# A Mamba block over 48 phases: softplus per unit, convolution and norm further ahead, middle tap on ScalarE

## The diff under test

Softplus, dt*u and its transposes go unit by unit (D0 to D5, U0 to U5 in the tables), each D 16 phases before its unit's first scan, with buffers of two or three units in place of whole directions. Convolution, x_proj and B/C move to other phases, with xc and xdbl doubled; the first norm of a block is made two blocks ahead. The middle tap of the convolution goes from VectorE to ScalarE. After each GELU or SiLU, ScalarE loads a table that holds both Exp and Ln. The opening and the end use the same phase loop (blocks -1 and 8). The core of the diff:

```diff
+PRE = {
+    "D2": ((0,), 1), "X1a": ((1,), 2), "X1b": ((2,), 3), "U1": ((3,), 4), "H0": ((4, 5), (6, 7)),
+    "D3": ((8,), 9), "U2": ((11,), 12), "H1": ((12, 13), (14, 15)),
+    "D4": ((16,), 17), "U3": ((19,), 20), "H2": ((20, 21), (22, 23)),
+    "D5": ((24,), 25), "U4": ((27,), 28), "XP": ((28, 29, 30), 31),
+    "D0": ((32,), 33), "U5": ((35,), 36), "Y0": ((36, 37), 38),
+    "D1": ((40,), 41), "U0": ((43,), 44), "Y1": ((45, 46), 47),
+}
+POST = {
+    "Z1": ((0, 1), 2), "BTB": ((2,), (3, 4)), "Y2": ((5, 5), 6), "Z2": ((6, 7), 8), "OUTP0": ((9, 10), 11),
...
+EXP_AFTER, LN_AFTER, SOFT_AFTER = 2, 4, (5, 6, 7, 8)
+STATS_AT, POWER_AT, NORMALISE_AT = 36, 38, 39
...
-        xc = sb("xc", [128, 2, CH, COLS])
+        xc = sb("xc", [128, 2, 2, CH, COLS])
...
-        dt = sb("dt", [128, 2, CH, COLS])
-        dtu = sb("dtu", [128, CH, COLS])
-        dtuT = sb("dtuT", [128, 2, PARTS, INNER])
+        dt = sb("dt", [128, 3, COLS])
+        dtu = sb("dtu", [128, 2, COLS])
+        dtuT = sb("dtuT", [128, 2, PARTS, 128])
+        one_e = sb("one_e", [128, 2, COLS])
+        log_e = sb("log_e", [128, 2, COLS])
...
+            def middle_tap(k, c):
+                at_least(act, *full(k, f"H{c}"))
+                at_least(act, "conv_ready", (CONVS - 1) * (CH * k + c))
+                a(padded(mid[:, :]), padded(ps[:, 6, 0:PER * WIDE])[:, :, MARGIN:MARGIN + L], ACT.Identity,
+                  scale=taps[:, c, TAPS - 1:TAPS], bias=chan[:, 0, c:c + 1]).then_inc(S["mid_ready"], 1)
+            def exp_tables():
+                nc.scalar.preload_act_table_set("natural_log_exp_and_others")
...
-            def soft(kk, dr):
...
-                a(dtu[:, :, :], dtu[:, :, :], ACT.Exp, scale=-1.0).then_inc(S["soft_e"], 1)
...
-                a(one_e[:, :, :], dtu[:, :, :], ACT.Identity, bias=1.0).then_inc(S["soft_o"], 1)
-                a(gl[:, :, :], dtu[:, :, :], ACT.Ln, bias=1.0)
...
-                a(one_e[:, :, :], one_e[:, :, :], ACT.Identity, bias=-1.0).then_inc(S["soft_l"], 1)
+            def soft_exp(k, j):
+                U = UNITS * k + j
+                at_least(act, *free(k, f"D{j}"))
+                a(dtu[:, U % 2, :], dtu[:, U % 2, :], ACT.Exp, scale=-1.0).then_inc(S["soft_e"], 1)
+            def soft_log(k, j):
+                U = UNITS * k + j
+                act.wait_ge(S["soft_e"], U + 1)
+                at_least(act, "dt_ready", U - 1)
+                w, e = one_e[:, U % 2, :], dtu[:, U % 2, :]
+                a(w, e, ACT.Identity, bias=1.0).then_inc(S["soft_o"], 1)
+                a(log_e[:, U % 2, :], e, ACT.Ln, bias=1.0)
+                act.wait_ge(S["soft_o"], U + 1)
+                a(w, w, ACT.Identity, bias=-1.0).then_inc(S["soft_l"], 1)
...
                 if i == 0:
-                    ins = v.tensor_scalar(padded(mid[:, :]), x[:, :, MARGIN:MARGIN + L], taps[:, c, TAPS - 1:TAPS],
-                                          chan[:, 0, c:c + 1], ALU.mult, ALU.add)
...
+                    at_least(dve, *full(kk, f"H{c}"))
+                    dve.wait_ge(S["mid_ready"], CH * kk + c + 1)
...
             stats(0)
-            for c in range(CH):
-                for i in range(CONVS):
-                    conv(0, c, i)
-            diagonals(0, 0, range(PARTS))
+            stats(1)
             dve.wait_ge(S["emb_hi"], 16 * (NSEQ - FIRST))
             mask_text(FIRST, NSEQ)
```

More of the change, by code:

```diff
@@ L65 @@
[L65 to L73, removed]
@@ new lines, with off, uses @@
+BY_DVE = ("H0", "H1", "H2", "BTB", "BTF", "Y0", "Y1", "Y2", "OUTP0", "OUTP1", "FC2_0", "FC2_1", "FFF_OUT0", "FFF_OUT1")
+def off(name):
+    return 1 if name in NEXT else -1 if name in BEFORE else 0
+def uses(table):
+    return [(k + off(n), n) for k in range(-1, BLOCKS + 1) for n in table if 0 <= k + off(n) < BLOCKS
+            and (0 <= k < BLOCKS or off(n))]
+PRE_USES, POST_USES = uses(PRE), uses(POST)
+PRE_COUNT, POST_COUNT = ({u: i for i, u in enumerate(us)} for us in (PRE_USES, POST_USES))
@@ new lines, in listed, with softs @@
+def listed(table, what):
+    out = {}
+    for n, use in table.items():
+        steps = use[what] if isinstance(use[what], tuple) else (use[what],)
+        for i, q in enumerate(steps):
+            out.setdefault(q, []).append((n, i))
+    return out
+PRE_PE, PRE_TAKE, POST_PE, POST_TAKE = listed(PRE, 0), listed(PRE, 1), listed(POST, 0), listed(POST, 1)
+CONV_OPS = ((0, 1, 2), (3, 4, 5))
+CONVS = 6
+def softs(after):
+    out = {}
+    for j in range(UNITS):
+        q = PRE[f"D{j}"][0][0]
+        for i, a in enumerate(after):
+            run, at = divmod(q + a, PHASES)
+            out.setdefault(at, []).append((j, i, off(f"D{j}") - run))
+    return out
@@ L204, in at_least, with bank_of, before, full @@
                 eng.wait_ge(S[name], value)
[L206 to L212, removed]
+        def bank_of(n):
+            return 6 if n in PRE else 7
+        def before(k, n):
+            return (PRE_COUNT if n in PRE else POST_COUNT)[(k, n)]
+        def full(k, n):
+            return ("pre_full" if n in PRE else "post_full", before(k, n) + 1 if k >= 0 else 0)
+        def free(k, n):
+            return ("pre_free" if n in PRE else "post_free", before(k, n) + 1 if k >= 0 else 0)
+        def is_free(n):
+            return S["pre_free" if n in PRE else "post_free"]
+        def there(k, n):
+            return (k + off(n), n) in (PRE_COUNT if n in PRE else POST_COUNT) and (0 <= k < BLOCKS or off(n) != 0)
         def tile(k, t):
@@ L467, in _ @@
                 rows(b)
[L468 to L499, removed]
@@ L500, in _ @@
-            product(BLOCKS * PHASES - 1)
-            last = BLOCKS - 1
-            add_bias(last)
-            post_power(last, 0)
-            add_rows(last)
-            post_power(last, 1)
-            for part in range(3):
-                walk(last, part)
+            for k in range(-1, BLOCKS + 1):
+                for q in range(PHASES):
+                    if 0 < k * PHASES + q <= BLOCKS * PHASES:
+                        product(k * PHASES + q - 1)
+                    for j, step, ahead in SOFTS.get(q, ()):
+                        if 0 <= k + ahead < BLOCKS:
+                            soft(k + ahead, j, step)
+                    if q == POWER_AT and 0 < k + 2 < BLOCKS:
+                        ln_power(k + 2)
+                    if k > 0:
+                        if q == NORM0_AT[1]:
+                            post_power(k - 1, 0)
+                        if q == NORM1_AT[1]:
+                            post_power(k - 1, 1)
+                        if q == BIAS_AT:
+                            add_bias(k - 1)
+                        if q == RESID_AT:
+                            add_rows(k - 1)
+                        if q in WALK_AT:
+                            walk(k - 1, WALK_AT.index(q))
@@ new lines, in take @@
+            def take(k, n):
+                at_least(act, *full(k, n))
+                done = is_free(n)
+                if n in ("X1a", "X1b"):
+                    half = ("X1a", "X1b").index(n)
+                    at_least(act, "x1_zero", 1)
+                    a(padded(x1T[:, k % 2, half, :])[:, :, MARGIN:MARGIN + L],
+                      pre_bank[0:HALF, :].rearrange("p (b l) -> p b l", b=PER), ACT.Identity,
+                      scale=gains[:, 0, half:half + 1], bias=gains[:, 1, half:half + 1]).then_inc(done, 1)
+                elif n in ("Z0", "Z1", "Z2"):
+                    c = int(n[1])
+                    at_least(act, *free(k - 1, f"Y{c}"))
+                    a(gate[:, c, :], ps[:, bank_of(n), 0:COLS], ACT.Identity).then_inc(done, 1)
+                elif n == "XP":
+                    at_least(act, "c_written", 128 * (k - 1))
+                    a(natural(xdbl[:, k % 2, :]), by_part(pre_bank[0:64 + XD, :]), ACT.Identity).then_inc(done, 1)
+                elif n[0] == "D":
+                    j = int(n[1])
+                    U, c = UNITS * k + j, j % CH
+                    at_least(act, "dtu_ready", U - 2)
+                    at_least(act, *full((U - 2) // UNITS, f"U{(U - 2) % UNITS}"))
+                    a(dt[:, U % 3, :], pre_bank, ACT.Relu, bias=chan[:, 1, c:c + 1])
+                    a(dtu[:, U % 2, :], pre_bank, ACT.Abs, bias=chan[:, 1, c:c + 1]).then_inc(done, 1)
+                elif n[0] == "U":
+                    U = UNITS * k + int(n[1])
+                    at_least(act, "filled", PAIRS * (U - 1))
+                    a(dtuT[:, U % 2, :, :], pre_bank.rearrange("p (j x) -> p j x", x=128), ACT.Identity).then_inc(done, 1)
+                elif n in ("NORM_T0", "NORM_T1"):
+                    half = int(n[-1])
+                    a(pT[:, half, :], post_bank[0:HALF, :], ACT.Identity, scale=gains[:, 2, half:half + 1],
+                      bias=gains[:, 3, half:half + 1]).then_inc(done, 1)
+                elif n[:3] == "FC1":
+                    c = int(n[-1])
+                    at_least(act, *full(k - 1, "FC2_1"))
```

(200 more changed lines are left out.)

339 lines of the change are left out of this document (77 added, 262 removed), and 4 rows, old and new, of the table POST.

## The program it belongs to

```python
xc = silu(causal_conv1d(xh, conv_w, conv_b))          # 4 taps, in either direction
x_dbl = einsum('bld,ed->ble', xc, x_proj_w)
dt_r, Bm, C = x_dbl[..., :12], x_dbl[..., 12:28], x_dbl[..., 28:]
dt = softplus(einsum('blr,dr->bld', dt_r, dt_proj_w) + dt_proj_b)
# scan over l, for 384 channels d and 16 states n
h = exp(dt * A) * h + (dt * u) * Bm
y = einsum('bdn,bn->bd', h, C)
y = (y + u * Dskip) * silu(z)
# twice (forward, backward), summed, then out_proj, norm, fc1, gelu, fc2, norm, tree layer
```

## Where the time went without the edit

| | before |
|---|---|
| median of three runs | 1397.67 us (1397.41 to 1399.32) |
| profiled execution: own time, span | 1399.18 us, 1397.4 us |
| TensorE busy | 1126.7 us (81%) |
| VectorE busy | 906.0 us (65%) |
| ScalarE busy | 821.2 us (59%) |
| GpSimd busy | 1005.0 us (72%) |
| TensorE granted clock, mean | 0.896 |

### Profiler output for the unedited kernel

The page is one execution under the profiler, slowest core; times in us unless marked ns, Lnnn a source line. Parts: engine busy times, 40 slices in busy tenths (PEclk is TensorE's granted clock), DMA queues, the critical chain, the costliest instruction groups (busy, mean ns, idle before and its releaser), DMA issues.

```text
span 1397.4 us, 24176 instructions
## 1 busy us (share of the span) xinstructions
PE 1126.7 (81%) x9544; PEld 624.4 (45%) x9544; DVE 906.0 (65%) x910; ACT 821.2 (59%) x1409; POOL 1005.0 (72%) x909
## 2 busy tenths in 40 slices
PE   2434988898889897898889897898889897899964
PEld 2212544454545454454545454454545454455523
DVE  6232886677566876677566876677566876587710
ACT  0046567746765577656765577656765577657421
POOL 0535878976689658986699668985699668987911
PEclk9655999999899998999899998999899998999975
DMA  6040020202011110202021110202021110202000
GB/s 195 12 123 3 1 92 2 91 2 91 3 68 33 51 43 10 91 1 91 2 69 33 53 41 12 89 1 91 2 69 32 56 38 13 89 11 82 1 9 9
DMA packets 32187, 63.02 MB, mean 45 GB/s; under 512 B 6429, under 2 KB 14730, under 8 KB 31946
## 3 DMA queue, kind: packets, MB, share of 16 engines
q1 hardware_dynamic: 30794, 59.89, 13.0%
q0 software_dynamic: 1280, 1.58, 0.8%
HBM read 58.71 MB, written 2.75 MB: 44 GB/s over the span
## 4 chain that ended last, share of the span: by engine, by line
PE 42%; POOL 21%; DVE 13%; ACT 13%; issue 10%; DMA 1%; SPq 0%; DVEq 0%; POOLq 0%; ACTq 0%
PE ps L814 11%; PE ps L828 10%; POOL hring L454 10%; DVE hring L1004 6%; PE ps L748 4%; PE ps L705 3%; ACT decay L598 3%; PE ps L780 3%; DVE xc L993 2%; PE ps L721 2%; POOL dt L382 2%; POOL gl L379 2%; DVE diagB L968 2%; PE ps L717 2%; POOL one_e L376 2%
## 5 line engine op out<-in xcount | busy, mean ns | idle before, releaser
L1004 DVE TENSOR_TENSOR_SCAN hring<-decay,ps 128x768 f32<-128x768 f32 x384 | 663.3, 1746 | 320.9 <-PE ps L814 283.1
L454 POOL TENSOR_TENSOR hring<-hring,crep 128x768 f32<-128x768 f32 x384 | 693.1, 1817 | 193.4 <-DVE hring L1004 191.6
L814 PE MATMUL ps<-diagB,dtuT 64*128 64x128 f32 x4608 | 390.0, 299 | 58.8 <-DVE hring L1004 58.7
L598 ACT ACTIVATE decay<-dt,a_neg 128x382 f32<-128x382 f32 x768 | 415.9, 607 | 32.0 <-DVE hring L1004 31.1
L814 PEld LDWEIGHTS ps<-diagB,dtuT 64*128 64x128 f32 x4608 | 313.4, 196 | 226.2 <-DVE hring L1004 117.1
L828 PE MATMUL ps<-hring,ident 64*64 64x384 f32 x3072 | 345.6, 522 | 5.0 <-ACT yhalf L612 4.7
L612 ACT ACTIVATE yhalf<-ps 128x384 f32<-128x384 f32 x96 | 41.8, 487 | 145.6 <-PE ps L828 145.6
L828 PEld LDWEIGHTS ps<-hring,ident 64*64 64x64 f32 x3072 | 84.1, 135 | 59.8 <-issue 13.2
L376 POOL TENSOR_TENSOR one_e<-one_e,dtu 128x384 f32<-128x384 f32 x48 | 47.9, 998 | 76.3 <-ACT one_e L587 76.3
L705 PE MATMUL ps<-yhalf,mask 128*64 128x384 f32 x192 | 76.1, 529 | 1.1 <-ACT yhalf L612 1.1
L1034 DVE TENSOR_TENSOR hh<-ps,hh 128x384 f32<-128x384 f32 (+1 forms) x48 | 21.8, 455 | 83.3 <-PE ps L748 45.4
(11 more groups left out here) (122 smaller groups left out, 1125.8 us busy)
## 6 DMA issues: line engine op xcount, KB each, us to landing
crep<-c_rows SPq DMA_DIRECT2D x128, 384.0 KB, 3.4
decay<-in_x_pad SPq DMA_DIRECT2D x2, 1024.0 KB, 7.4
crep<-in_patches SPq DMA_DIRECT2D x1, 2048.0 KB, 8.6
out<-hh SPq DMA_DIRECT2D x16, 96.0 KB, 2.5
c_rows<-xdbl SPq DMA_DIRECT2D x64, 6.0 KB
out<-hh SPq DMA_DIRECT2D x16, 48.0 KB, 2.5
w_in<-in_w_in SPq DMA_DIRECT2D x1, 576.0 KB
w_fc<-in_w_fc SPq DMA_DIRECT2D x2, 288.0 KB
```

The costliest lines, as they stand in the source:

```text
L454: g.tensor_tensor(h, h, crep[:, i, :], ALU.mult).then_inc(S["prodd"], 1)
L598: ins = a(dst[:, :, n, 0:L - 1], src, ACT.Exp, scale=a_neg[:, dr, c, 2 * i + n:2 * i + n + 1])
L814: ins = mm(bank[:, :, p, :], dtuT[rows, dr, p, c * 128:(c + 1) * 128], diagB[rows, dr, p, 2 * i * SPAN:(2 * i + 2) * SPAN], start=True, st ...
L1004: v.tensor_tensor_scan(hring[:, Q % HRING, :][:, way], decay[:, Q % DECAYS, dr:dr + PHASE][:, way], filled[:, way], 0.0, ALU.mult, ALU.add ...
```

## A guess before measuring

No single engine was taken to bound the kernel. Per block, 9, 2.5 and 2 us less 3 gave about 10.5, plus 1 for clock: 11.5 times eight is 92 us, so 1305 us, between 1265 and 1360.

## Measured

The kernel now needs 6.0% less time.

The kernel after takes 1311.81 us (median of four runs, 1311.2 to 1315.5), the kernel before on the same chip 1397.54 us; the ratio is 0.9395, 95% interval 0.937 to 0.9419. The profiled execution has a span of 1310.1 us. First the page of the kernel after: busy time by engine, and two of the costliest groups.

The account below looks back on a forecast made before the run.

Parts of the forecast that it names:

- The clock term: TensorE's granted clock, 0.86 in the GpSimd stretch, was to rise with fewer gaps and return another 1 us per block.
- The net gain in waiting: TensorE's idle time of 21.2 us per block was to fall by about 10.5 us, after 3 us given back.
- uneven phases: Phases staying uneven, with fills only two deep and GpSimd near 85% busy, were to give back 3 us per block.
- The GELU and SiLU stretch: TensorE idles 3.4 us while ScalarE runs GELU and SiLU; the later projection was to hide perhaps 2.5 us.
- The softplus stretches: TensorE idles 3.4 us during ScalarE's three-chunk softplus, 8.1 us while GpSimd works it off; about 9 of 11.5 to go.
- VectorE's share: TensorE idles 4.2 us while VectorE has diagonals, convolution and scans together; perhaps 2 us of it was to go.
- The tap's 2 us per block: Moving the convolution's middle tap to ScalarE was to take 2 us per block from VectorE, 15.9 us over 8 blocks.
- Table loads: ScalarE was to lose part of the 47.5 us of table reloads in front of decays; no gain in time was given.
- The opening: Before the first scan, at 131.51 us: little change, convolution waiting for the last gather but only one unit's softplus preceding.
- The strongest way to slower: VectorE waits about 5 us for ScalarE's tap in each of 24 chunks: about 1426 us; chance of slower 0.09.

## Afterwards

### Why the direction and the size came out, and which steps did not

**Main cause.** A block of two sequences takes 48 phases, six units of eight, and every engine works through one queue in order. In the kernel before, the softplus of three chunks stood in these queues as one burst. TensorE's largest wait in a block, 6.2 us, was for a copy of 0.47 us that ScalarE made for the tree layer behind that burst and its two table loads: 37.6 us in all, against 0.6 in the kernel after. With only the table loads taken out of the kernel before, this wait fell to 20.5 us and the time by 30.8. The kernel after, too, needs the spread: with the softplus of three chunks put back into it and nearly everything else kept, it took 1378.85 us for 1311.81, 67.0 us more, where the whole gain is 85.7. There GpSimd holds TensorE up, 63.4 us in all for the tree walk and 23.4 for products, where the kernel after has 46.2 and 1.5. Spreading again only GpSimd's steps of the forward direction gave 36.4 us back (1342.41 us). What a block won by it lies nearly all in its last unit, where GpSimd's load went from 32.9 to 27.2 us and the unit from 34.5 to 28.5. The other 30.6 us are not divided further; some 7 us lie in the opening, where the first scan comes at 139.2 us for 132.5.

**What stays open.** The 67.0 us are not the spread's share of the gain. The burst was put back at other phases than it had in the kernel before, over the tree walk, and cost 63.4 us of waiting for the walk, where the kernel before had 34.5. With it in these new places TensorE idled only 0.6 us in the unit where it had idled 7.2 before, although ScalarE made three chunks at once there again. So how much of the lost 37.6 us of waiting is due to the spread, and how much to the new places of softplus and tree layer, is not shown.

**The joint table and the tap are the other parts.** Without the joint table the kernel after took 28.6 us more; the table alone made the kernel before 30.8 us faster. With the tap back on VectorE it took 16.8 us more. The three add up to 112 us, more than the whole, so they overlap. What the new places of convolution, x_proj and norm are worth alone was not tried: with the softplus bunched, everything else together (1378.85 us) was slower than the table alone (1367.26 us), but with the bunch at other phases than in the kernel before.

**The sum.** The prediction was 11.5 us per block times eight, 92 us; measured were 12.9 us in the middle blocks (157.0 to 144.1) and 85.7 us in all. In the two traces the first scan comes 1.0 us later, the first block wins 6.7 us, the second 18.3, the next five 65.1, the last loses 3.5, and the end behind it wins 1.6: together 87.3, the difference of the spans. Multiplying by eight was too much for the first block and wrong for the last. That the sum came within 7 us of the measured time is in part luck: its terms missed in both directions, as the next paragraphs show, and the misses nearly cancelled.

**The clock term was mis-sized.** It was put at 1 us per block. TensorE's busy time fell by 4.4 us (135.76 to 131.37), as the mean granted clock rose from 0.93 to 0.96; in the unit where ScalarE made the softplus of three chunks, 0.82 became 1.00. The net gain in waiting was put at 10.5 us, with 3 us given back to uneven phases, and was 8.8.

**The GELU and SiLU stretch failed.** Taking the projection behind SiLU four phases later was to hide 2.5 of 3.4 us. That projection's own wait for SiLU, 2.3 us per block, did go: 21.8 us in all became 7.8, in the opening. But the stretch idles TensorE 4.2 us per block after, in waits of 0.8, 0.6 and 2.8 us. ScalarE still runs both functions and four table loads of 1.28 us in a row, and behind them stand decays that scans wait for and a copy of y that TensorE's next sum waits for: TensorE's waits for this copy rose from 4.7 to 22.6 us in all.

**The softplus stretches vanished only in part, and this is the largest miss.** About 9 of 11.5 us were to go. In the last two units TensorE's idle time went from 7.2 and 4.3 to 0.1 and 6.8 us, so 4.6 us went. The prediction put 8.1 of the 11.5 us down to GpSimd working off the softplus between its products. Of these, 2.8 us were the rest of the wait for ScalarE's copy and 4.1 us the wait for the last step of the tree walk, which stayed: GpSimd's load in the last unit, 26.3 us, did not change, while TensorE's own work there fell from 25.4 to 20.8 us, as 170 matmuls stand there for 195. So it waits 46.2 us in all for the walk, 34.5 before. With the walk moved three phases earlier TensorE waited 28.4 us for products instead and the kernel took 1306.61 us, 5.2 us less.

**VectorE's share was too small.** It was put at 2 of 4.2 us. In the same stretch, 34 to 56 us into the block, TensorE idles 1.1 us after, so 3.1 us went. Some 13 us into the block, a wait of 1.7 us for another copy by ScalarE went too; the prediction had not named it. The tap's 2 us per block were read as VectorE's time; with the tap put back the loss was 2.1 us per block, but through a short wait of TensorE behind which its granted clock fell: 26.04 us at 0.87 for 23.18 us at 1.00 in the same unit of two blocks.

**Table loads had no price of their own.** The prediction named them as something that ScalarE loses and put no time on it. Two loads of 1.28 us stood in each three-chunk softplus, in front of Ln and of the decays that followed, and taking these loads away was worth 30.8 us with nothing else changed. The Trainium skill, ScalarE: Activation LUTs, section "Table sets: the hidden batching unit", says that one set holds both exp and ln; the runs agree, with 49 loads in place of 80. The Trainium skill, ScalarE: Activation LUTs, section "What ACT_TABLE_LOAD costs", gives 1283 ns for a load and about 1380 ns more for a drain. The trace shows 1283 ns; of a drain it shows nothing here, as Ln starts at 685.28 us behind a load that began at 683.99, and the load itself 0.02 us behind the operation before it.

**The opening and the strongest way to slower.** The opening was foreseen to change little, and the first scan moved by 1.0 us, though the joint table brought it 3.4 us there (135.9 us without it), so the rest of the change cost some 4 us. The strongest way to slower, that VectorE would wait some 5 us for each tap, did not come true: it waited 13.1 us for all of them, in ten waits.

### What to carry to other kernels

Sum each engine's load per stretch between two points of the pipeline, not per kernel: a helper engine that is 72% busy on average still sets the time of any stretch in which it holds more work than the main engine, and moving work out of that stretch paid about one for one (5.7 us of work for 6.0 us of time). A burst costs through what stands behind it in its queue: look for the short step there that another engine needs, as here a copy of 0.47 us behind which TensorE stood 6.2 us. Price such a move also by the clock that the main engine gets back when its gaps close, from rows at either level; here that was a third of the gain per block. When the last wait names one late step, ask whether that engine is full in the stretch before moving the step.

### What the runs showed of the hardware

With the convolution's tap on VectorE, a wait of TensorE of 1.81 us stood ahead of otherwise equal work in two blocks. In one the mean granted clock of the next unit was 0.87, in the other 1.00, which alone made 2.9 us of difference in that unit. The 2 us of VectorE time that the tap took per block were thereby worth a loss of the same size, although VectorE was only 68% busy without it. A table load took 1.28 us, and the operations before and behind it followed within 0.02 us.
